# Where four experts' weights are fetched: between the maxima's broadcasts, or behind the last own outputs

## The diff under test

Experts 1 to 11 were fetched one each behind the broadcasts of chunks 5 to 15, and experts 12 to 14 after `own_done` had reached 16. Now experts 1 to 7 are fetched behind the broadcasts of chunks 5 to 11, and experts 8 to 14 after `own_done` has reached 16, ahead of the four base stores. No bytes, slots or other orders change.

```diff
         LATE = 2
+        LATER = 4
...
                 if n == 4 + NW:
                     sp.wait_ge(tr1_ready, NT)
                     sp.wait_ge(ve_ready, NT)
-                if 4 < n < NW + 6:
+                if 4 < n < NW + 6 - LATER:
                     load_expert(n - 4)
             sp.wait_ge(own_done, NT)
-            for e in range(NW + 2, NSLOT):
+            for e in range(NW + 2 - LATER, NSLOT):
                 load_expert(e)
             for q in range(B):
                 store_base(q)
```

## The computation

```python
x = x + xattn(_layernorm(x), ctx, ctx, igate_kernel, igate_bias, fgate_kernel, fgate_bias)
    # per head: D = exp(log_D - max_log_D); C = (q @ k.T / sqrt(32)) * D
    # h = C / (max(|C.sum|, exp(-max_log_D)) + EPS) @ v, then an RMS norm of each head
x = x + ffn(_layernorm(x), w_router, w_gate, w_up, w_down)
    # top1, pos = argmax(probs), running count per expert; slot = top1 * C + pos if pos < C
    # buf[slot] = xt;  y = (silu(buf @ w_gate[e]) * (buf @ w_up[e])) @ w_down[e]
    # out = xt + y[slot] * gate   (xt alone where no slot was left)
```

## Where the time went without the edit

| what | value |
|---|---|
| time, median of 3 runs | 244.08 us (243.9 to 246.0) |
| the profiled execution's own time | 242.12 us |
| its span | 240.3 us |
| mean granted clock of TensorE | 0.865 |
| busy: PE, VectorE, ScalarE, GpSimd | 75%, 65%, 44%, 52% |
| bytes moved by DMA | 50.48 MB, mean 210 GB/s |

### One profiled run, no edit

One profiled execution on the slowest core, in us unless ns is written; L12 is line 12 of the kernel. 1 busy time (PEld: TensorE's weight loads), 2 busy tenths in 40 slices (PEclk: granted clock), 3 DMA queues, 4 the chain that ended last, 5 costly groups with the idle time before them and its releaser, 6 DMA issues.

```text
span 240.3 us, 9479 instructions
## 1 busy us (share of the span) xinstructions
PE 181.2 (75%) x3936; PEld 147.6 (61%) x3936; DVE 155.9 (65%) x427; ACT 105.8 (44%) x296; POOL 124.2 (52%) x126
## 2 busy tenths in 40 slices
PE   0898782855595685958773249899999999999980
PEld 0666662743374464747552149788888888888860
DVE  3775777857797799899795881255555556555540
ACT  2456776998576976595827340011111111111110
POOL 3131006310629443976879564336767576666752
PEclk9999687657599979797796556999999999999997
DMA  7999839256776977392017947758999999810100
GB/s 192 349 322 282 222 76 362 70 165 221 223 234 230 300 271 273 128 347 81 3 47 224 325 157 257 180 150 298 360 359 325 347 330 329 230 38 24 31 24 20
DMA packets 32426, 50.48 MB, mean 210 GB/s; under 512 B 5219, under 2 KB 17002, under 8 KB 32384
## 3 DMA queue, kind: packets, MB, share of 16 engines
q1 hardware_dynamic: 30080, 45.75, 60.8%
q0 software_dynamic: 2304, 4.12, 5.2%
HBM read 40.92 MB, written 9.58 MB: 210 GB/s over the span
## 4 chain that ended last, share of the span: by engine, by line
PE 48%; DVE 18%; issue 10%; ACT 7%; DMA 6%; SPq 6%; POOL 3%; POOLq 1%; ACTq 0%; DVEq 0%
PE pq L872 17%; PE pq L881 13%; DMA decay<-mrows 3%; DVE decay L1064 3%; PE pstate L890 3%; ACT decay L518 3%; POOL small L402 2%; DMA bias<-_L_xattn_fgate_bias_dram 2%; PE pown L751 2%; PE pearly L733 2%; SPq L261 2%; DVE hs L1120 2%; SPq L258 1%; PE pq L711 1%; PE pearly L856 1%
## 5 line engine op out<-in xcount | busy, mean ns | idle before, releaser
L630 ACT ACTIVATE qkT<-pq 128x160 f32<-128x160 f32 x32 | 9.7, 304 | 80.4 <-PE pq L872 76.1
L447 POOL DMA_INDIRECT out_dram<-qkT x32 | 29.2, 911 | 28.5 <-DVE qkT L1301 27.5
L518 ACT ACTIVATE decay<-decay,tok 128x128 f32<-128x128 f32 x128 | 39.7, 392 | 1.8 <-POOL decay L376 1.7
L402 POOL TENSOR_TENSOR small<-small,cst 128x16 f32<-128x16 f32 x8 | 23.8, 2978 | 31.2 <-DVE small L1094 31.2
L376 POOL TENSOR_SCALAR_AFFINE_SELECT decay<-decay 128x1024 f32<-128x1024 f32 x16 | 18.7, 1186 | 24.1 <-DMA decay<-mrows 23.7
L872 PE MATMUL pq<-qkT,W 128*64 128x80 f32 x704 | 29.3, 236 | 0.0
L440 POOL TENSOR_TENSOR qkT<-qkT 80x256 f32<-80x256 f32 x32 | 23.6, 738 | 6.9 <-DVE qkT L1278 6.3
L872 PEld LDWEIGHTS pq<-qkT,W 128*64 128x64 f32 x704 | 25.8, 138 | 2.1 <-issue 0.4
L1292 DVE TENSOR_TENSOR qkT<-pq,qkT 128x160 f32<-128x160 f32 x32 | 10.4, 325 | 24.9 <-ACT qkT L630 24.9
L711 PE MATMUL pq<-qkT 32*128 32x128 f32 x256 | 13.4, 330 | 14.4 <-DVE decay L1064 14.4
L881 PE MATMUL pq<-W,qkT 128*80 128x256 f32 x88 | 23.8, 394 | 0.0
(11 more groups left out here) (149 smaller groups left out, 378.9 us busy)
## 6 DMA issues: line engine op xcount, KB each, us to landing
decay<-mrows SPq DMA_DIRECT2D x16, 512.0 KB, 4.5
W<-in_L_ffn_w_gate_dram SPq DMA_DIRECT2D x22, 256.0 KB, 4.1
W<-in_L_ffn_w_up_dram SPq DMA_DIRECT2D x22, 256.0 KB, 4.3
W<-in_L_ffn_w_down_dram SPq DMA_DIRECT2D x22, 256.0 KB, 5.1
xbuf<-xinit SPq DMA_DIRECT2D x1, 2600.0 KB, 13.5
qkT<-xbuf SPq DMA_DIRECT2D x7, 325.0 KB, 7.9
out_dram<-ve SPq DMA_DIRECT2D x4, 512.0 KB, 3.8
rowsX<-in_x_dram SPq DMA_DIRECT2D x3, 512.0 KB, 7.3
```

The source lines that it names most:

```text
L402: nc.gpsimd.tensor_tensor(small[:, 4 + u % 2].rearrange("p c h -> p (c h)"), small[:, 2 + u % 2].rearrange("p c h -> p (c h)"), neghalf, A ...
L447: nc.gpsimd.indirect_dma_start(out=out_rows, out_offset=bass.IndirectOffsetOnAxis(ap=erow[0:C, d % NR, D + 3:D + 4].bitcast(U32), axis=0), ...
L518: last = nc.scalar.activation(v, v, ACT.Exp, bias=tok[:, f, c, r0 + h:r0 + h + 1])
```

## Measured

New time over old: 1.0147, so slower.

The changed kernel took 247.97 us (median of 4 runs, 247.09 to 249.1) against 243.99 us (4 runs, 243.79 to 246.0) of the kernel before: a ratio of 1.0147, 95% interval 1.0079 to 1.0215. The span of the profiled execution is 246.0 us, that of the kernel before was 240.3 us. The execution that was profiled before was a short one for its kernel, at 242.12 us, so not all of the 5.7 us between the two spans is the change.

A forecast was written before the change was run, and what follows sets the result against it. It took VectorE's chunk loop, with GpSimd's head scale, to bound 70 to 126 us, not DMA; 2.5 us late rows, less 1.1 hidden, plus 0.4, less 0.3 gave about +1.5 us: 245.5 us, range 243.4 to 248.6.

The forecast's parts named there:

- the sum: Whole kernel: 2.5 us late rows, less 1.1 hidden, plus 0.4 for last scatters, less 0.3 from the loop: about +1.5 us.
- three outcomes: Whole kernel's time: faster by over 1%, chance 0.07; within 1%, 0.65; slower by over 1%, 0.28.
- 2.5 late: Tail: the experts' first rows are in at about 154.5 instead of 151.98 us, behind the queue's 8.9 MB.
- 1.1 hidden: Before the expert stage: PE's last fill-in matmuls hide 1.1 us of a late row load, nothing of a late scatter.
- 0.4 for the scatters: Tail: the last scatters share the engines with stores that were gone before, some 0.4 us more.
- The drain: Behind 126 us: 8.9 MB of fetches, stores and scatters take 26 us at 343 GB/s, about 128.3 to 154.3 us.
- The loop gives back 0.3 us: Chunk loop, 70 to 126 us: not bound by DMA, so taking out four experts' fetches returns 0.3 us at most.

## Review

### Why the prediction was right: the direction held, the sum was too small

It forecast 245.5 us (243.4 to 248.6), a small loss; measured was 247.97 us against 243.99, 4.0 us more where 1.5 were forecast. Of its three outcomes it thought within 1% the likeliest (0.65) and gave slower by over 1% 0.28; the ratio is 1.0147, and its interval, 1.0079 to 1.0215, takes in a little of the first and most of the second. The time lies in the range, near its upper end; the sum priced the tail at 1.8 us (2.5 late, 1.1 hidden, 0.4 for the scatters), and with the tail alone changed it cost 2.8, a fall of PE's clock included that the sum had no term for.

**The main cause.** GpSimd's scatters of the routed rows land late, because the four experts' 12 fetches of 256 KB, moved into the tail behind the last own outputs, fill the DMA engines while the scatters and the base rows' stores run. From the end of the last scatter's instruction to the first load of the experts' rows, which waits for all scatters, the kernel before takes 2.12 us (in two traces), the changed one 4.58 and 4.92 us. Over all eight traces the split is clean: where DMA moved 222 to 225 GB/s while the last four scatters were issued, this took 2.12 to 2.15 us (five traces), and where it moved 383 to 389 GB/s, 4.56 to 4.92 us (three). With the loop left as it was and only those 12 fetches added behind the last own outputs, the kernel took 246.69 us against 243.91, ratio 1.0126 (1.0051 to 1.0201), and that wait was 4.56 us. The change as a whole has 1.0147 (1.0079 to 1.0215) and, timed again, 1.0121 (1.0031 to 1.0211): the tail alone accounts for it within the intervals.

The traces say the same of the stretch from the sixteenth and last masked scores (VectorE's product of scores and decay, one per chunk of the loop) to the end: 116.2 to 116.9 us in three traces with the old tail, 118.8 and 121.2 in two of the changed kernel, 120.0 with the 12 fetches added to the tail alone. With the fetches taken out of the tail again and put behind the last broadcast it is back at 116.9.

**"The row load comes 2.5 us late behind the queue's backlog, the scatters cost 0.4 us": size right, place wrong.** The rows' loads were not delayed in the queue. The first lands 2.0 us after its issue in both kernels (150.00 to 151.98 before, 156.40 to 158.41 after). All of the 2.5 us sat in the scatters. The drain itself was sized well: 26 us were forecast, and DMA was full until about 155.5 us (398 GB/s from 154 to 155 us, 212 in the next microsecond, 25 in the one behind), 25.6 us after the first late fetch was issued at 129.93. It was slower than the forecast's 343 GB/s at first, 198 from 130 to 135 us, and faster later, 390 to 395 from 140 to 155 us. But the loads of the rows were not standing in that queue. They waited for the scatters, which were complete only behind the backlog, at 156.4 us, and which the forecast had given 0.4 us. Had the scatters landed in their 2.1 us, the loads would have been issued into what was left of the backlog; no run shows what that would have cost. The Trainium skill, "DMA: Bandwidth & Descriptors", section "Queues, rings and completion order", says that each DMA engine takes its queues in turn, a packet at a time, and that the write which reports a transfer complete lands only after all earlier writes of that engine, on any queue. The late landing of scatters that sit on a queue of their own agrees with both; no run here separates the two.

**"PE's fill-in matmuls hide 1.1 us of a late row load, but nothing of a late scatter": not a term to count on.** PE's last 20 fill-in matmuls wait for the scatters themselves, so a late scatter pushes them and everything behind once PE stands there. The forecast took its 1.1 us off because it had put the delay on the row load. In the trace it was read from, PE happened to come to these matmuls 1.0 us after the scatters had landed, which hides as much of a late scatter too. In the other four traces without late fetches in the tail that margin was 0.9, 0.8, 0.5 and nothing (when the kernel before was traced again, PE already waited 0.17 us). In the changed kernel the landing came 2.5 and 2.8 us later, and PE waited 1.63 and 2.19 us.

**Left out: the clock.** When PE waits longer for the scatters, its granted clock can fall from 2.4 to 1.2 GHz just as the expert stage begins, as three traces show. After a wait of 1.63 us it did not (the 20 fill-in matmuls took 2.50 us). After 2.19 us they took 3.47 us, and the first expert's 32 gate and up matmuls 2.40 in place of 1.33. After 2.7 us, in the run with only the 12 fetches added to the tail, they took 4.08 us and the first expert lost nothing. So 1.6 to 2.0 us come on top of the wait in two of three traces. The Trainium skill, "TensorE: Matmul & The Clock Gate", section "What's actually happening", has the same two levels of the clock, the lower one after idleness. The traces show both levels (1.00 and 0.50 of full speed), and the lower one after two of the three waits.

**"The loop gives back 0.3 us": it gave back nothing that can be seen.** From the eighth masked scores, behind which the four fetches lay, to the sixteenth the kernel before took 41.95 and 43.02 us in two traces, the changed one 41.83 and 42.07. Six of the eight steps are equal to 0.1 us in all four (the ninth to the tenth: 5.95 and 5.94 before, 5.93 and 5.95 after); the other two vary with and without the fetches. No engine is seen to wait for a broadcast there in the kernel before, and taking the fetches from beside them changed nothing.

**What stays open.** One step of the loop, from the seventh to the eighth masked scores, took 4.70 and 4.73 us in two traces of the kernel before and 6.33 and 6.41 us in two of the changed one, though all transfers issued up to there are the same. The timelines of VectorE, kernel before and kernel after:

```profile
76.76 1.21 DVE L1064 SCALAR_TENSOR_TENSOR decay<-pq,decay 128x1024 f32<-128x1024 f32 x1
...
81.46 1.23 DVE L1064 SCALAR_TENSOR_TENSOR decay<-pq,decay 128x1024 f32<-128x1024 f32 x1
```

```profile
79.05 1.21 DVE L1065 SCALAR_TENSOR_TENSOR decay<-pq,decay 128x1024 f32<-128x1024 f32 x1
...
85.38 1.22 DVE L1065 SCALAR_TENSOR_TENSOR decay<-pq,decay 128x1024 f32<-128x1024 f32 x1
```

And the timeline of PE in between, first the kernel before, then the kernel after:

```profile
74.31 0.19 PE L774 MATMUL pstate<-state,dg 128*32 128x33 f32 x1 [2.45 <-issue]
...
74.57 0.73 PE L711 MATMUL pq<-qkT 32*128 32x128 f32 x16
```

```profile
76.77 0.21 PE L775 MATMUL pstate<-state,dg 128*32 128x33 f32 x1 [2.70 <-issue]
...
77.15 1.24 PE L712 MATMUL pq<-qkT 32*128 32x128 f32 x16
```

What can be read: PE stands 1.9 to 3.0 us in the same place in all eight traces, and the step goes with that wait. Where it was 1.90, 2.06 and 2.45 us the step took 4.55 to 4.73 us, where it was 2.51 to 3.03 us, 5.49 to 6.41. In the four traces without the four experts' fetches in the loop the clock is at 1.2 GHz when PE goes on (1.24 us for the 16 matmuls shown last), in the four traces with them it is still at 2.4 GHz (0.73 us). Why is not settled: up to there the transfers are the same in all of them, and four traces against four don't tell a property of the program from chance. With six waits more on SyncE and every transfer in its old place the step took 5.58 us, and the kernel 243.51 us against 243.91; with the fetches put behind the rows' loads it took 5.49. So a longer step is not bound to the new order, and the kernel with six waits more was not slower for it. A share of the changed kernel's loss in the loop stays possible: the medians leave 4.0 - 2.8 = 1.2 us beside the tail, well inside the intervals. At the sixteenth masked scores, 123.41 to 127.45 us in the four traces with the old loop and 125.22 and 127.21 in the two of the changed kernel, it can't be told from nothing.

**Other places for the four fetches were no better.** Put behind the last broadcast, into a stretch with idle DMA engines, the scatters landed in 2.13 us again, but the kernel took 247.12 us against 244.41, ratio 1.0083 (1.0036 to 1.0129): PE stood for 3.35 us ahead of the fifteenth masked scores, and the loss is all in the loop. Put behind the rows' loads, the scatters landed in 2.12 us, and the kernel took 246.78 us, ratio 1.012 (1.0073 to 1.0166): a later row load landed only after 13.7 us, and PE was idle for 1.2 of 20 us in the expert stage. In all three places tried as a block the bytes cost time; one expert behind each broadcast was the place where nothing was seen to wait for them.

### What to carry to other kernels

Before moving a block of fetches, find the transfer in the new stretch that everything waits for, and price its landing under a full DMA engine, not only its place in its own queue: here 3 MB more took it from 2.1 to 4.6 us and more. Then ask what the engine that waits for it does with its clock. Compare traces from a mark just ahead of the changed stretch to the end, and not by their spans. And trace the unchanged program twice: two executions of it lay 4 us apart at the sixteenth masked scores, as much as the change costs.

### What the hardware showed that was not expected

PE stands idle between matmuls with nothing that the profile names as a releaser: 1.90 to 3.03 us around 75 us in each of the eight traces, in the middle of a run of like matmuls, and around 52 us 2.79 us in three of them (the kernel before twice, and the one with six waits more) and 1.53 or 1.54 us in the other five, whose programs have issued the same transfers up to there; and 3.35 us up to 121.8 us in the kernel with 12 fetches put behind the last broadcast, where no other trace has such a stall.

The stalls around 52 and 75 us sit at fixed places of PE's program, and the profile has a DMA queue for instructions, q8, with 31 packets of 16 KB in both kernels. PE has 7,872 instructions there, 254 for each packet. In each of the eight traces one packet of q8 starts 2.2 to 2.6 us before PE goes on around 75 us, wherever the stall began, and one starts about 2.6 us before it goes on at 121.8 us. Around 52 us the nearest packet lies further back, 3.6 to 5.0 us. That PE waits at 75 and 121.8 us for its own instructions, behind the fetches on the same DMA engines, is the reading that fits; it is inferred, no run took the instructions' traffic apart, and at 52 us the packets support it less. The Trainium skill, "Runtime: NRT & Kernel Launch", section "Instruction fetch mechanics", calls the cost of crossing from one block of instructions to the next mostly hidden; if the reading holds, these traces show it in the open.
